# Node rows added to the expert results instead of entering the final sum by an identity product, and K/V squares and sums some pair steps later

**Profile.** The page is one execution under the profiler, slowest core; times in us unless marked ns, Lnnn a source line. Parts: engine busy times, 40 slices in busy tenths (PEclk is TensorE's granted clock), DMA queues, the critical chain, the costliest instruction groups (busy, mean ns, idle before and its releaser), DMA issues. The chain is left out here.

```text
span 954.4 us, 22342 instructions
## 1 busy us (share of the span) xinstructions
PE 833.8 (87%) x4937; PEld 696.3 (73%) x4939; DVE 581.9 (61%) x1909; ACT 664.8 (70%) x1857; POOL 543.5 (57%) x574
## 2 busy tenths in 40 slices
PE   4876778988899988998887999775899999999986
PEld 3754556876578766886665887674899999999865
DVE  7899977977698976985435444694223332222257
ACT  2666469998988898987998999542555555555543
POOL 1547767776777777776777773322355545555300
PEclk9977989998999999999998999655999999999988
DMA  7633323332333333333333784753233333333375
GB/s 251 234 127 101 95 84 96 97 101 87 106 101 100 96 106 106 101 101 90 101 107 104 215 264 136 223 194 113 89 109 105 107 110 102 109 106 108 93 243 172
DMA packets 72838, 121.48 MB, mean 127 GB/s; under 512 B 13015, under 2 KB 51051, under 8 KB 72715
## 3 DMA queue, kind: packets, MB, share of 16 engines
q0 software_dynamic: 26160, 71.47, 24.5%
q1 hardware_dynamic: 45697, 47.60, 16.1%
q10 hardware_dynamic: 858, 1.00, 0.4%
HBM read 98.60 MB, written 21.42 MB: 126 GB/s over the span
## 5 line engine op out<-in xcount | busy, mean ns | idle before, releaser
L383 POOL DMA_INDIRECT w_all<-h_table,w_all x392 | 387.1, 988 | 145.5 <-issue 108.8
L964 PE MATMUL bank<-w_all,spread 128*128 x1268 | 329.9, 401 | 53.0 <-ACT spread L454 31.2
L964 PEld LDWEIGHTS bank<-w_all,spread 128*128 128x128 f32 x1268 | 239.0, 198 | 115.9 <-issue 86.3
L454 ACT ACTIVATE spread<-spread,w_all 128x128 f32<-128x128 f32 x634 | 274.3, 479 | 0.4 <-ACT spread L451 0.2
L451 ACT ACTIVATE spread<-node_numbers,w_all 128x128 f32 x634 | 216.6, 389 | 71.8 <-PE bank L964 55.7
L650 DVE TENSOR_TENSOR nodes<-nodes,bank 128x256 f32 x317 | 132.3, 417 | 90.7 <-PE bank L964 63.1
L1201 ACT ACTIVATE tile_work<-bank,b_columns 128x128 f32<-128x128 f32 x256 | 73.2, 368 | 113.8 <-PE bank L1314 106.3
L1301 PEld LDWEIGHTS bank<-tile_work,w_now 128*128 128x128 f32 x1024 | 125.9, 194 | 3.7 <-issue 0.4
L1301 PE MATMUL bank<-tile_work,w_now 128*128 128x128 f32 x1024 | 126.5, 277 | 0.2 <-issue 0.2
L1314 PE MATMUL bank<-w_all,tile_work 128*128 x512 | 122.5, 383 | 2.4 <-DMA w_all<-in_L_ffn_w_dram 2.4
L1148 POOL DMA_INDIRECT expert_out<-tile_work,put_row x64 | 62.5, 977 | 107.7 <-DVE tile_work L1494 107.7
(11 more groups left out here) (215 smaller groups left out, 874.9 us busy)
## 6 DMA issues: line engine op xcount, KB each, us to landing
w_all<-in_L_ffn_w_dram SPq DMA_DIRECT2D x32, 512.0 KB, 9.6
b_now<-in_L_ffn_b_dram SPq DMA_DIRECT2D x64, 128.0 KB, 3.0
h_table<-w_all SPq DMA_DIRECT2D x25, 256.0 KB, 2.1
w_all<-h_table,w_all POOLq DMA_INDIRECT x392
w_all<-expert_out SPq DMA_DIRECT2D x24, 256.0 KB, 4.2
z_rows<-normed_nodes POOLq DMA_DIRECT2D x25, 128.0 KB, 5.1
out_dram<-w_all SPq DMA_DIRECT2D x24, 128.0 KB, 3.0
nodes<-in_x_dram SPq DMA_DIRECT2D x4, 640.0 KB, 7.5
```

The lines of the kernel that those rows point to most:

```text
L383: G.indirect_dma_start(m.fetched[:, g_all % RING, h, :], None, m.h_table, bass.IndirectOffsetOnAxis(ap=index[:, k % 2, g, h:h + 1], axis=0 ...
L454: A.activation(to(n), to(n), ACT.Relu, scale=field(2, h), bias=field(1, h)).then_inc(s["spread_made"], 1)
L964: last = T.matmul(pair_tile[J % 3], spread[:, (HALVES[J] - 2 + h) % (2 * RSP), :], m.fetched[:, bass.ds(at, 1), h, :].rearrange("p a d -> ...
```

**Starting point.**

| what | value |
|---|---|
| median of 3 runs | 957.75 us (955.34 to 958.64) |
| the profiled execution | 956.51 us, span 954.4 us |
| mean granted TensorE clock | 0.928 of full speed |
| PE busy | 833.8 us (87%) |
| ACT busy | 664.8 us (70%) |
| DVE busy | 581.9 us (61%) |
| POOL busy | 543.5 us (57%) |

**Computes.**

```python
# L0_mix: linear attention, four heads of 64
k = _layer_norm(k, ln_k_g, ln_k_b)
v = _layer_norm(v, ln_v_g, ln_v_b)
kv = jnp.einsum('bhsd,bhse->bhde', k, v) / S
...
# L0_ffn: x here is the layer-normed node row, called z in the kernel
topk_vals, topk_idx = jax.lax.top_k(gate_logits, K)          # K = 2
topk_w = jax.nn.softmax(topk_vals, axis=-1)                  # the two weights sum to 1
h = jax.nn.relu(jnp.einsum('bsh,ehf->bsef', x, w1) + b1)
expert_out = jnp.einsum('bsef,efh->bseh', h, w2) + b2
sel = jnp.take_along_axis(expert_out, topk_idx[:, :, :, None], axis=2)
moe = jnp.sum(topk_w[..., None] * sel, axis=2)
y = x + moe
mu = jnp.mean(y, axis=-1, keepdims=True)
var = jnp.var(y, axis=-1, keepdims=True)
return (y - mu) / jnp.sqrt(var + EPS) * gamma + beta
```

**Patch.** In the expert stage VectorE adds the gathered node row z to each expert result, after the bias, so that both expert rows of a node carry z; since the two weights sum to 1, the weighted sum then holds z once. The product with the identity (`seed`) goes. The gather into a buffer of z now waits until the last reader of that buffer, the new addition (`y_ready`), has finished, and stands behind that wait in GpSimd's order. In the edge stage, the K/V steps counted from the keys' product move: square from 1 to 3, reduce from 2 to 4, root from 3 to 5, scale from 4 to 6, gather from 5 to 8; what follows them (`FOLD` and all counted from it) starts 2 steps later.

```diff
--- before.py
+++ after.py
@@ -205,13 +205,13 @@
     for _ in range(NT):
         at.append(J)
         J += 9 if FINE[PART_OF[J]] else 7
-    return at, J
+    return at, J + 2
 
 
 PREPARE = 30
 KV_AT, FOLD = kv_steps()
 KEYS, SQUARE, REDUCE, ROOT, SCALE, GATHER = ({at + (fine if FINE[PART_OF[at]] else coarse): i for i, at in enumerate(KV_AT)}
-                                             for coarse, fine in ((0, 0), (1, 2), (2, 3), (3, 5), (4, 6), (5, 8)))
+                                             for coarse, fine in ((0, 0), (3, 2), (4, 3), (5, 5), (6, 6), (8, 8)))
 LAST_SLOW = SLOW[-1]
 PROJECT, MIXED, WEFF, WEFF_ADD = FOLD + 2 * LAST_SLOW, FOLD + 4 * LAST_SLOW, FOLD + 6 * LAST_SLOW, FOLD + 9 * LAST_SLOW
 MIX_FIRST, MIX_EVERY, MIX_LATE = FOLD + 10 * LAST_SLOW, 2, 3
@@ -1133,7 +1133,7 @@
             pool.nop(nofuse=True)
 
             def take(j):
-                wait(pool, s["tile_psum"], j - ZR + 1)
+                wait(pool, s["y_ready"], j - ZR + 1)
                 G.indirect_dma_start(z[:, j % ZR, :], None, m.z_rows,
                                      bass.IndirectOffsetOnAxis(ap=take_i[:, j:j + 1], axis=0)).then_inc(taken[j % ZR], 16)
 
@@ -1142,9 +1142,9 @@
             pool.wait_ge(s["put_ready"], 1)
             pool.nop(nofuse=True)
             for j in range(MT):
+                pool.wait_ge(s["y_ready"], j + 1)
                 if j + ZR < MT:
                     take(j + ZR)
-                pool.wait_ge(s["y_ready"], j + 1)
                 G.indirect_dma_start(m.expert_out, bass.IndirectOffsetOnAxis(ap=put_i[:, j:j + 1], axis=0),
                                      y[:, j % YR, :], None).then_inc(put[j % YR], 16)
 
@@ -1331,25 +1331,18 @@
                     pe.wait_ge(s["w2_in"], 16 * NE)
                 output(j)
 
-            def seed(t):
-                wait(pe, s["centred"], t - SUMS + 1)
-                T.matmul(b_sum[t % SUMS][:, 0:D], m.ident, z_all[:, t, :], start=True, stop=False)
-
             def add_up(t):
                 n = TAIL if t == NT - 1 else P
                 pe.wait_ge(s["diagonal_ready"], t + 1)
                 pe.wait_ge(landed[t], 16)
+                wait(pe, s["centred"], t - SUMS + 1)
                 for r in range(2):
                     last = T.matmul(b_sum[t % SUMS][:, 0:D], diagonal[0:n, t, r * P:(r + 1) * P], got[0:n, t, r, :],
-                                    start=False, stop=(r == 1))
+                                    start=(r == 0), stop=(r == 1))
                 last.then_inc(s["sum_psum"], 1)
 
             pe.wait_ge(s["y_ready"], MT)
-            seed(0)
-            seed(1)
             for t in range(NT):
-                if t + 2 < NT:
-                    seed(t + 2)
                 add_up(t)
 
         @block.vector
@@ -1491,7 +1484,8 @@
                 dve.wait_ge(b2_in[j % 2], 16 * (j // 2 + 1))
                 if j >= YR:
                     dve.wait_ge(*put_done(j - YR))
-                V.tensor_tensor(y[:, j % YR, :], b_y[j % 2][:, 0:D], b2_now[:, j % 2, :], ALU.add).then_inc(s["y_ready"], 1)
+                c.link(V.tensor_tensor(y[:, j % YR, :], b_y[j % 2][:, 0:D], b2_now[:, j % 2, :], ALU.add))
+                V.tensor_tensor(y[:, j % YR, :], y[:, j % YR, :], z[:, j % ZR, :], ALU.add).then_inc(s["y_ready"], 1)
 
             def stats(t):
                 dve.wait_ge(s["sum_psum"], t + 1)
```

**Predicted.** TensorE was taken to pace the last stage until VectorE became its limit, and to fill the expert stage's 3.73 us period. 957.75 - 3.5 (last stage) + 0.9 (expert stage) - 1.2 (pair stage) = 953.95, so 954.0 us; range 948.5 to 959.0 us.

**Effect.** The kernel now needs 1.4% more time.

The changed kernel took 969.83 us (median of 4 runs, 968.55 to 971.43), beside 958.19 us of the kernel before: a ratio of 1.0143 (95% interval 1.0115 to 1.0170), so slower: the medians are 11.6 us apart, and the ratio makes it about 13.7 us. The profiled execution took 968.55 us, its span was 966.4 us.

A forecast was written before the change was run, and what follows sets the result against it.

The forecast's parts named there:

- The late gather: Expert stage: node-row gather lands after its transpose, 0.3 us late in 59 tiles; about 972 us, chance under one in ten.
- The 4.4 us: Expert stage: time between the second addition that releases a gather and the transpose wanting it, against a 3.0 us landing.
- 3.5 us back in the last stage: Last stage: 15.4 us less identity work makes VectorE the limit; at most 4.3 us, 0.8 us left for store waits.
- VectorE's wait of 10.6 us for the sums: Last stage: about 6.3 us before the first sum's end at 912.4 us stay; at most 4.3 us are TensorE's pace.
- 0.9 us lost at the end of the expert stage: Expert stage's end: last bias load released one addition later, then the second addition follows; two times about 0.45 us.
- 1.2 us back in the pair stage: Pair stage: ScalarE's 13.2 us wait for the keys' product vanishes, but only 1.2 us count, since ScalarE ran ahead.
- TensorE's wait for the scaled keys: Pair stage: TensorE's 6.5 us wait should move to the next keys' product, not vanish.

**Why the prediction was wrong.**

The prediction was 954.0 us, a little faster than 957.75; measured were 969.83 us.

The main cause of the slower time: with the node row added after the experts' product, a buffer of gathered node rows is in use until the result is done, and with 5 buffers the next gather into it starts only 3.68 us ahead of the transpose that reads it (its lead), where it was 7.1 us before. Gathers landed in 2.8 us at the least, 3.0 us in the median, and up to 5.1 us (6.2 us for one of the first five). So 13 of the 64 tiles came more than 0.3 us late and TensorE, which sets the pace of this stage with one tile in 3.73 us, lost 15.5 us. With the whole change and a sixth buffer, taken from the four for expert results, all of it went (954.67 us, ratio 0.9977 with an interval of 0.9959 to 0.9995), and the later release put into the kernel before, with nothing else of the change, cost 5.9 us (ratio 1.0062).

Point by point:

- **The late gather, which the prediction named as its strongest rival, with about 972 us and under one chance in ten.** The mechanism was named rightly and its chance was wrong. Two terms failed. The 4.4 us from the end of the second addition to the transpose came out (4.43 us), but they were taken for the gather's lead: GpSimd starts the gather 0.75 us after that end, a term put at nothing, and 3.68 us were left. Of this, 0.47 us came from waiting twice for the same value: with a single wait the start came 0.28 us after the addition, the lead was 4.16 us, and the time 1.0034 of the kernel before in place of 1.0143. And the lead was held against the median landing of 3.0 us, not against the longest: of the 26 landings that the trace of the kernel before tells, the longest were 4.8 us, and 4.4 us behind the first five, which its lead of 7.1 us hid. The rival's price was put on the wrong shape too: not 0.3 us in each of 59 tiles, but 0.4 to 2.3 us in 13.
- **3.5 us back in the last stage, since TensorE paces it with the identity product.** This step failed: the last stage took 48.23 us with the product and 48.25 us without it. VectorE's wait of 10.6 us for the sums was split wrongly. The first statistics started at 913.87 us, so 7.75 us of it, not 6.3, lay ahead of the first sum's end (the forecast's 912.4 us was the end of the first of the sum's four matmul records, and the last ended at 913.74 us). The other 2.85 us lie ahead of the next three statistics, 1.84 and 0.68 us of them ahead of the first two; TensorE ran without a break there, in part at its lower clock (0.62 of full speed from 913 to 918 us). Behind these three no idle time stands before the statistics. In the steady part VectorE was already near its own pace. In the timeline of the kernel before, VectorE's statistics followed each other after 1.29 to 1.30 us:

```profile
924.42 0.43 DVE L1498 BATCH_NORM_STATS2 rt_stats<-bank 128x6 f32<-128x256 f32 x1
...
925.71 0.43 DVE L1498 BATCH_NORM_STATS2 rt_stats<-bank 128x6 f32<-128x256 f32 x1
```

  and in the kernel after, in 1.24 to 1.25 us:

```profile
937.71 0.42 DVE L1492 BATCH_NORM_STATS2 rt_stats<-bank 128x6 f32<-128x256 f32 x1
...
938.96 0.42 DVE L1492 BATCH_NORM_STATS2 rt_stats<-bank 128x6 f32<-128x256 f32 x1
```

  That is 0.05 us for each of the 17 distances of this kind, 0.8 us: TensorE did set the pace, by that much and no more. It was given back: the first three distances between statistics grew by 0.2 us together (913.87 to 919.24 us before, 925.91 to 931.48 us after), the wait for stores from 2.05 to 2.33 us, and three later distances are 1.44, 1.34 and 1.32 us. From the first statistics to the last result it is 37.55 us before and 37.53 us after. Taking 15.4 us of work from an engine is worth only the distance to the next one's pace.
- **0.9 us lost at the end of the expert stage, by the later bias load and the second addition.** In the traces this holds: from the start of the last result but one to the end of the last, 2.24 us before and 3.15 us after. The second addition costs nothing else; alone in the kernel before, it gave a ratio of 0.9979 (0.9962 to 0.9997).
- **1.2 us back in the pair stage, with ScalarE's wait of 13.2 us gone and TensorE's wait for the scaled keys moved.** This held. The wait of ScalarE is gone, TensorE's wait stands ahead of the next keys' product (3.9 us in 210 to 520 us, its weight loads 8.0 us) and no more ahead of the gathering one, and the K/V steps alone gave a ratio of 0.9982 (0.9969 to 0.9996), 1.7 us. The ScalarE wait of 13.2 us and TensorE's moved together, so which of them gave the gain is not shown; the 1.7 us are about an eighth of the 13.2 us.

The sum for the two profiled executions, whose spans differ by 12.0 us (954.4 and 966.4): 1.8 us sooner at the first transposes, 2.4 us less in the first four tiles (14.8 and 17.2 us, where TensorE also waits for expert weights; 15.2 to 15.7 us in other runs, old steps or new, so this is no part of the change), 15.4 us more for late gathers, 0.9 us more at the end of the expert stage, and nothing in the last: 12.1 us.

Not all of the 15.5 us is a lead too short for its landing. Five of the 13 late tiles are among the last twelve, and they have 6.6 us; two of these, one behind the other, have 4.3 us. For the first of the two, GpSimd started the gather 3.28 us and not 0.75 us after the addition that released it (which ended at 882.16 us). It had stood idle for 4.22 us, behind no wait that the profile shows. TensorE waited 1.68 us for this gather. The next tile's gather had landed about 3 us ahead of its transpose, and the tile was late because TensorE, after its wait, ran at a granted clock of 0.50 (890.2 to 892.0 us): eight products took 3.44 us, where they take 1.89 us at the full clock.

```profile
885.44 0.97 POOL L1137 DMA_INDIRECT tile_work<-z_rows,take_row  x1 [4.22 <-issue]
...
889.26 0.44 PE L1292 MATMUL bank<-constants,tile_work 128*128 128x128 f32 x2 [1.68 <-DMA tile_work<-z_rows,take_row]
...
890.24 3.44 PE L1314 MATMUL bank<-w_all,tile_work 128*128 x8 [0.55 <-issue]
```

With the later release put alone into the kernel before, the same two tiles were 1.9 and 2.5 us late; with a single wait ahead of the gather, 0.6 and 0.8 us. From 880 to 900 us the changed kernel's four gathers also landed later than elsewhere, in 3.7 to 4.6 us with a median of 3.9 us; in the kernel before the median there is 3.9 us too, and hidden. Why GpSimd paused and why these gathers land later was not tried.

The Trainium skill's page "DMA: Bandwidth & Descriptors", in the section "Anatomy of one DMA — SWDGE (gpsimd) path", fits a DMA from GpSimd with 2.0 us and the bytes over 436e3; for the 128 KB of a gather (128 rows of 1 KB) that would be 2.3 us, an estimate by that page. The traces have 2.7 us as the shortest, and up to 5.1 us in the steady part, so here the measurement decides: a lead laid out by the fit alone would be too short. The Trainium skill's section "Latency and other measured facts" of the same page puts the access to HBM at 0.2 us in the mean and 2 us at high load. The spread of 2.3 us between the shortest and longest landing here is of that size, but no run here shows what the memory was doing.

**What to carry to other kernels.**

When a new reader is put at the end of a buffer's life, count the buffer again: from the moment that the new reader lets go, including the start of the issuing engine, to the moment the next reader wants the data, and hold that against the longest landing in the trace, not the median; one more buffer was worth 1.6% here. Count the lead in the old kernel the same way: there the place in the issuing engine's order set it, and not the buffer, which was free 11 us earlier. Before taking work off the engine that paces a stage, look for the next engine's own period, in the distance between its instructions where it waits for nothing: that distance, not the work taken away, is the gain. And a wait that vanishes on an engine running ahead can be worth little: here about an eighth of it, with a wait of TensorE moved beside it.

**What the runs showed of the hardware.**

A second wait on GpSimd for a value that the first has already seen put 0.47 us between the release and the start of the gather (0.75 against 0.28 us). It did not put as much between the release and the landing: the median of that was 3.77 us with two waits and 3.76 us with one, while the gathers that landed too late fell from 15 to 7 of 59.

In the last stage TensorE began at its lower clock in both kernels. Before, the granted clock was 0.62 from 913 to 918 us and 1.00 from 918 to 945 us; after, with no products until the rows had landed, it was 0.50 from 923 to 928 us (1.2 GHz, half of 2.4 GHz), 0.73 from 928 to 933 us and 1.00 from 933 to 953 us. A tile's two weighted sums took 2.05 us at the lower level and 1.03 us at the full one; what TensorE had done before was to stand idle for 7.04 us, waiting for the rows (3.95 us in the kernel before, after six of the identity's products). In the expert stage of the changed kernel the granted clock fell to 0.50 too, once, behind a wait of 1.68 us for a gather that GpSimd had started late; the kernel before stayed at 1.00 from 700 to 900 us.
